# A state-space mixer and a ternary feed-forward on one core: eight additions to the running sum placed singly in eight quarters, where they stood in pairs in four

## The chip, the cores and the metric

The kernel runs on one core of a Trainium2 chip. The metric is the device time of one execution in microseconds (us), the median over several executions. The core has five engines that each run their own program in order and meet at semaphores: TensorE (PE in the profile; PEld are its weight loads), VectorE (DVE), ScalarE (ACT), GpSimd (POOL) and SyncE (SP), which issues the transfers.

## The reference

Input `x` is 4 x 256 x 512. A layer norm of it feeds two branches, and both are added to `x`:

```python
xn = _layernorm(x, axis=-1)
x = x + mixer(xn, in_proj_w, conv_w, conv_b, dt_bias, A_log, D, norm_w, out_proj_w) + ffn(xn, w_gate, w_up, w_down)

# mixer (128 heads of 64, 8 groups of 16 heads, states of 128, chunks of 128 tokens)
gate, hBC, dt = split(xn @ in_proj_w.T)
hBC = silu(causal_conv_of_4_taps(hBC) + conv_b)          # -> hs, B, C
Y = (C B^T, masked by the decays of dt and A) (hs * dt) + hs * D
g = Y * silu(gate)
per group of 1024 channels: g * rsqrt(mean(g * g) + eps) * norm_w
return g @ out_proj_w.T

# ffn: weights rounded to -1, 0, 1 times their mean absolute value
return (gate * up) @ down.T
```

The norm of a group is one factor per token, so a group's share of the output projection can be summed up first and scaled afterwards.

## The kernel before, in words

A prologue computes the layer norm, the feed-forward and the decays; `acc`, 8 tiles of 128 tokens by 512, then holds `x` plus the feed-forward. The mixer adds its eight groups to `acc` one after the other. Groups 1 to 7 are alike; on VectorE, ScalarE and GpSimd they are a loop, on TensorE the same program is written out group by group.

A group has 18 weight tiles (B, C, then x and gate in turn for eight pairs of heads) and each tile is used on two halves of the 1024 tokens: 36 quarters. In each quarter `project` (L796) makes 12 matmuls of 128 x 512 into one of three PSUM banks. Tiles with an even number, from tile 2 on, are x tiles, and odd ones gate tiles, so the quarters go x, x, gate, gate; quarters 16 and 17, 20 and 21, 24 and 25 belong to x tiles, the rest of 16 to 27 to gate tiles. A matmul is recorded as computing in a few shapes; all are float32 or its rounded form.

The work on a unit (a pair of heads on half of the tokens; unit `u`, 16 in a group) is spread over the quarters behind its projection, by tables of offsets: `unit_at(t, 8)`, `unit_at(t, 9)`, `unit_at(t, 11)` and `unit_at(t, 12)` give the unit that an engine treats in quarter `t`, one every second quarter. Each engine's order is written out by hand in its own `group`:

- TensorE, quarter `t`: `project`; `project_out` (L858 to L860, a tile of the output projection of an earlier pair of heads); in odd quarters `y_of` (L810, L814), which waits until `gate_y` of the unit before has read the only bank for y; in even quarters `transpose_x` (L825), which waits until `times_dt` (L1060) of the unit before has read its bank.
- VectorE, quarter `t`: in odd quarters `times_dt`; in even quarters `gate_y` (L1070, then L1074, which multiplies y with the gate, writes `zs` and lets `y_of` go on); then `gate_half` (L1053) in a gate quarter or three taps of the convolution (L1022) in an x quarter, and the `silu` (L1042) of an x quarter one quarter later; then `gather` (L1102, L1105), which takes a tile of the output projection out of PSUM and copies it to `acc_g` or adds it there; then the additions that this case is about; then in quarters 7, 15, 23 and 31 `split_out` (L1089, two operations).
- ScalarE makes the first tap (L929), the tanh (L921), the decays of a unit (L944, L950, L954, in two halves), the high parts of the gated unit (L965) and its squares (L970).
- GpSimd multiplies the decays with C B^T (L1190, two products a unit, `dec`), makes the low parts of weights (L1180) and of the gated unit (L1199), and sums the squares (L1205), for which a later `silu` waits because both use `xs`.

A tile of a group's output is whole when 32 gathers are done (`gather` 24 + k completes tile k; gather 31 stands in quarter 18 of the next group). `add_group(g, k)` (L1118) multiplies tile k of `acc_g` with the norm factor and adds it to `acc`. It waits for the factor and for gather 24 + k, and the `gather` that writes tile k of the next group (from quarter 20 on) waits for it. Both its inputs lie in SBUF, as do those of L1042 and L1089; L1053, L1060, L1070, L1074, L1102 and L1105 take one from PSUM.

Of the kernel before, what the change touches and what calls it, by code (L numbers as in the profile page):

```python
# [65 lines left out]
def kind(t):  # L66

    tile, n = t // 2, t % 2
    if tile < 2:
        return tile, n, t  # L70
    return tile, n, (4 + (tile - 2) + n if tile % 2 == 0 else None)


def unit_at(t, offset):

    for late in (0, 1):
        x = t - offset + late * QUARTERS
        if x >= 0 and x % 2 == 0 and x // 2 < UNITS:
            return late, x // 2
    return None  # L80
# [571 lines left out]
def mixer(nc, ps, xn_hi, xn_lo, acc, c_tok, dt_tok, d0_tok, mask, ident, ones1, w_raw, w_hi, w_lo, par,  # L652
          s_wraw, s_whi, s_wlo, w_in, w_out, decays, out):
    with ExitStack() as ctx:
# [83 lines left out]
        with nc.Block() as block:  # L738
# [274 lines left out]
            def _(dve):  # L1013
                def other_taps(g, t):
                    tile, _, c = kind(t)
                    dve.wait_ge(s_conv, g * CONVS + c + 1)
                    for d in range(1, TAPS):

                        if d >= 2:
                            dve.wait_ge(s_tap, g * 2 * CONVS + 2 * c + d - 1)  # L1020
                        cur = taps_view(conv(g, c), d, S)
                        tap = dve.scalar_tensor_tensor(out=cur, in0=taps_view(ps[:, t % 3, :], 0, S - d),  # L1022
                                                       scalar=par[:, tile, 3 - d:4 - d], in1=cur,
                                                       op0=ALU.mult, op1=ALU.add)
                        tap.then_inc(s_tap if d < TAPS - 1 else s_pfree, 1)

                def silu(g, t):

                    tile, n, c = kind(t)
                    i = TANH.index(t)  # L1030
                    dve.wait_ge(s_tanh, g * QUARTERS + i + 1)
                    if tile >= 2:

                        u = tile - 2 + n
                        if 4 <= u < 6:
                            dve.wait_ge(s_g, g * UNITS + u - 3)
                        elif u >= 6:
                            dve.wait_ge(s_ssq, g * 14 + u - 5)
                        else:
                            wait(dve, s_ssq, (g - 1) * 14 + u + 11)  # L1040
                    dst = bs if tile == 0 else cs if tile == 1 else xs[:, (tile - 2) // 2 % 2, :]
                    dve.scalar_tensor_tensor(out=dst[:, n * HT:(n + 1) * HT], in0=th[:, i % 2, :], scalar=1.0,  # L1042
                                             in1=conv(g, c), op0=ALU.add, op1=ALU.mult).then_inc(s_silu, 1)

                def gate_half(g, t):
                    tile, n, _ = kind(t)
                    j = (tile - 3) // 2
                    i = TANH.index(t)
                    dve.wait_ge(s_tanh, g * QUARTERS + i + 1)
                    before = g * UNITS + 2 * (j - 2) + n + 1  # L1050
                    wait(dve, s_glo, before)
                    wait(dve, s_sq, before)
                    dve.scalar_tensor_tensor(out=zs[:, j % 2, n * HT:(n + 1) * HT], in0=th[:, i % 2, :],  # L1053
                                             scalar=1.0, in1=ps[:, t % 3, :], op0=ALU.add,
                                             op1=ALU.mult).then_inc(s_pfree, 1)

                def times_dt(g, u):
                    j, n = u // 2, u % 2
                    dve.wait_ge(s_xt, g * UNITS + u + 1)
                    dve.tensor_tensor(xdt[:, u % 2, :, :, :],  # L1060
                                      ps[:, BANK_X, :].rearrange("p (c e f) -> p c e f", c=4, e=2),
                                      dt_g[:, 4 * n:4 * n + 4, 2 * j:2 * j + 2].unsqueeze(3)
                                      .to_broadcast([P, 4, 2, HP]), ALU.mult).then_inc(s_xdt, 1)

                def gate_y(g, u):
                    j, n = u // 2, u % 2
                    dve.wait_ge(s_y, g * UNITS + u + 1)
                    x = xs[:, j % 2, n * HT:(n + 1) * HT]
                    z = zs[:, j % 2, n * HT:(n + 1) * HT]
                    dve.scalar_tensor_tensor(out=y_bank, in0=x, scalar=par[:, 2 * j + 2, 5:6], in1=y_bank,  # L1070
                                             op0=ALU.mult, op1=ALU.add).then_inc(s_dx, 1)
                    dve.wait_ge(s_pfree, g * QUARTERS + 4 * (j + 1) + 2 + n + 1)
                    dve.wait_ge(s_dx, g * UNITS + u + 1)
                    dve.tensor_tensor(z, z, y_bank, ALU.mult).then_inc(s_g, 1)  # L1074
# [33 lines left out]
                def mean_square(g):  # L1108

                    dve.wait_ge(s_sum, g + 1)  # L1110
                    wait(dve, s_r, g)
                    dve.tensor_scalar(mean[:, :], ps[:, BANK_BC, 3 * P:3 * P + TT], 1.0 / GROUP_W, 16 * EPS,
                                      ALU.mult, ALU.add).then_inc(s_mean, 1)

                def add_group(g, t):
                    dve.wait_ge(s_r, g + 1)
                    dve.wait_ge(s_o_dve, g * OPS + 24 + t + 1)
                    dve.scalar_tensor_tensor(out=acc[:, t, :], in0=acc_g[:, t, :], scalar=rg[:, t:t + 1],  # L1118
                                             in1=acc[:, t, :], op0=ALU.mult, op1=ALU.add).then_inc(s_add, 1)

                def slices(g):

                    wait(dve, s_exp, g * 2 * UNITS)
                    wait(dve, s_xdt, g * UNITS)
                    if isinstance(g, int):
                        heads = slice(g * HG, (g + 1) * HG)
                    else:
                        heads = bass.ds(g * HG, HG)
                    dve.tensor_copy(c_g[:, :, :], c_tok[:, :, heads]).then_inc(s_slices, 1)
                    dve.tensor_copy(dt_g[:, :, :], dt_tok[:, :, heads]).then_inc(s_slices, 1)  # L1130
                    dve.tensor_copy(d0_g[:, :, :], d0_tok[:, :, heads]).then_inc(s_slices, 1)

                def group(g, new, late):
                    for t in range(QUARTERS if new else 20):
                        at = unit_at(t, 9)
                        if at and (late if at[0] else new):
                            times_dt(g - at[0], at[1])
                        at = unit_at(t, 12)
                        if at and (late if at[0] else new):
                            gate_y(g - at[0], at[1])  # L1140
                        if new:
                            if kind(t)[2] is None:
                                gate_half(g, t)
                            else:
                                other_taps(g, t)
                            if t and kind(t - 1)[2] is not None:
                                silu(g, t - 1)
                            if t == 5:
                                slices(g)
                        if t == 11 and not new:  # L1150
                            mean_square(g - 1)
                        at = out_at(t, new)
                        if at and (late if at[0] else new):
                            gather(g - at[0], at[1], last=not new)
                        if new and 5 <= t < 9:
                            mask_b_c(g, t - 5)
                        if new and late and t == 8:
                            mean_square(g - 1)
                        if new and late and t in (17, 19, 21, 23):
                            add_group(g - 1, t - 17)  # L1160
                            add_group(g - 1, t - 16)
                        if not new and 12 <= t < 16:
                            add_group(g - 1, 2 * (t - 12))
                            if t < 15:
                                add_group(g - 1, 2 * (t - 12) + 1)
                        for p in range(4):
                            if t == 15 + 8 * p - (QUARTERS if p == 3 else 0) and (late if p == 3 else new):
                                split_out(g - (p == 3), p)

                group(0, True, False)  # L1170
                with dve.Fori(1, G) as g:
                    group(g, True, True)
# [122 lines left out]
```

## Time and profile before

| what | value |
|---|---|
| time, median of 3 runs | 1690.75 us (1690.69 to 1690.83) |
| the profiled execution itself | 1689.1 us, its span 1687.4 us |
| granted TensorE clock over the span | 0.995 |
| TensorE matmuls, weight loads | 96%, 74% busy |
| VectorE, ScalarE, GpSimd | 76%, 70%, 63% busy |
| mean HBM traffic | 81 GB/s |
| additions (L1118) | 64, of which 56 in groups 1 to 7 |

The span is the stretch from the first to the last instruction of one profiled execution. Shares are averages over the whole span; which engine holds up which, and where in a group, stands only in the waits and in the order of time. The granted clock is a share of full speed, 2.4 GHz; 0.5 is the lower level of 1.2 GHz. A quarter of a group is met in the order of time at the first L796 of each twelve matmuls.

### The profile page before, as it was taken

What the parts mean: (1) busy time and instruction counts of PE and PEld (TensorE: products, weight loads), DVE (VectorE), ACT (ScalarE), POOL (GpSimd) and SP (SyncE); (2) the same over time, 40 slices, a digit from 0 to 9 for tenths busy, and PEclk for the clock granted to TensorE, in tenths of its full rate; (3) what the DMA queues carried; (4) which work ended last, traced back from release to release, by engine and by line L of the source; (5) the groups of instructions that cost most, each with busy time, mean ns of one, the idle gap of its engine ahead of it and who ended that gap; (6) DMA issues with size and microseconds to landing.
All of it is one profiled execution on the core that took longest, in us unless ns stands there. A gap on an engine that the chain in (4) does not pass through costs nothing.

```text
span 1687.4 us, 27976 instructions
## 1 busy us (share of the span) xinstructions
PE 1622.3 (96%) x8436; PEld 1256.1 (74%) x8436; DVE 1277.2 (76%) x1801; ACT 1175.6 (70%) x2876; POOL 1062.7 (63%) x686
## 2 busy tenths in 40 slices
PE   7999999999999999999999999999999999999997
PEld 5777777777677777777677777777677777777676
DVE  7962777777878687777878687777878687777876
ACT  5411798858786778858786777858786777858784
POOL 1900487746686577746686577746686577746685
PEclk9999999999999999999999999999999999999999
DMA  7000332223232222222222222223232222223221
GB/s 270 2 24 1 101 106 89 76 70 95 82 95 77 64 88 88 77 71 93 84 93 76 65 88 88 77 69 95 82 95 76 64 89 88 77 70 95 81 83 64
DMA packets 65601, 137.86 MB, mean 82 GB/s; under 512 B 5312, under 2 KB 5312, under 8 KB 65440
## 3 DMA queue, kind: packets, MB, share of 16 engines
q1 hardware_dynamic: 65440, 135.98, 25.3%
q8 instruction: 68, 1.11, 0.3%
q14 instruction: 93, 0.76, 0.1%
HBM read 133.34 MB, written 2.62 MB: 81 GB/s over the span
## 4 chain that ended last, share of the span: by engine, by line
PE 64%; DVE 15%; ACT 4%; issue 4%; POOL 2%; DVEq 1%; ACTq 0%; POOLq 0%
PE ps L796 37%; DVE acc L1118 6%; PE ps L810 5%; PE ps L860 5%; PE ps L859 5%; PE ps L858 5%; PE ps L825 2%; PE ps L814 2%; DVE cv L1022 2%; POOL ssq L1205 1%; DVE zs L1074 1%; ACT dec L944 1%; DVE ps L1070 1%; ACT cv L929 1%; PE ps L867 1%
## 5 line engine op out<-in xcount | busy, mean ns | idle before, releaser
L1190 POOL TENSOR_TENSOR dec<-dec,cb 128x768 f32<-128x768 f32 x256 | 491.3, 1919 | 265.0 <-ACT dec L954 263.6
L1022 DVE SCALAR_TENSOR_TENSOR cv<-ps,par,cv 128x510 f32<-128x510 f32 (+2 forms) x456 | 340.3, 746 | 152.9 <-ACT cv L929 142.1
L796 PE MATMUL ps<-xn_hi,w_hi 128*128 128x512 f32 x1152 | 343.3, 420 | 1.1 <-PEq L248 1.1
L944 ACT ACTIVATE dec<-c_row,c_g 128x128 f32<-128x128 f32 x1024 | 324.5, 390 | 0.0
L796 PE MATMUL ps<-xn_lo,w_hi 128*128 128x512 f32 x1152 | 317.0, 397 | 0.0
L796 PE MATMUL ps<-xn_hi,w_lo 128*128 128x512 f32 x1152 | 315.9, 396 | 0.0
L1199 POOL TENSOR_TENSOR g_lo<-zs,g_hi 128x512 fp32r<-128x512 f32 x128 | 171.8, 1342 | 183.9 <-ACT g_hi L965 183.9
L796 PEld LDWEIGHTS ps<-xn_hi,w_lo 128*128 128x128 f32 x1152 | 217.3, 189 | 53.3
L796 PEld LDWEIGHTS ps<-xn_lo,w_hi 128*128 128x128 f32 x1152 | 217.6, 189 | 52.6
L796 PEld LDWEIGHTS ps<-xn_hi,w_hi 128*128 128x128 f32 x1152 | 197.9, 190 | 50.5 <-issue 21.5
L1180 POOL TENSOR_TENSOR w_lo<-w_raw,w_hi 128x512 fp32r<-128x512 f32 x143 | 205.3, 1436 | 43.1 <-ACT w_hi L902 43.1
L929 ACT ACTIVATE cv<-ps,par 128x512 f32<-128x512 f32 x152 | 117.3, 772 | 154.4 <-PE ps L796 129.0
L858 PE MATMUL ps<-wo_hi,g_hi 128*128 128x512 f32 x512 | 201.8, 394 | 1.1 <-DVE acc_g L1102 1.1
L860 PE MATMUL ps<-wo_hi,g_lo 128*128 128x512 f32 x512 | 202.5, 396 | 0.0
L859 PE MATMUL ps<-wo_lo,g_hi 128*128 128x512 f32 x512 | 201.1, 393 | 0.0
L810 PE MATMUL ps<-dec,xdt 128*64 128x256 f32 x1024 | 162.4, 396 | 33.4 <-DVE zs L1074 30.9
L965 ACT ACTIVATE g_hi<-zs 128x512 fp32r<-128x512 f32 x128 | 80.3, 627 | 161.1 <-DVE zs L1074 160.6
L1042 DVE SCALAR_TENSOR_TENSOR xs<-th,cv 128x512 f32<-128x512 f32 x124 | 95.0, 766 | 115.2 <-POOL ssq L1205 115.2
L950 ACT ACTIVATE dec<-c_row,d_g 128x128 f32<-128x128 f32 x512 | 174.7, 389 | 0.0
L954 ACT ACTIVATE dec<-dec 128x512 f32<-128x512 f32 x256 | 158.2, 618 | 0.0
L1205 POOL TENSOR_TENSOR ssq<-ssq,xs 128x512 f32<-128x512 f32 x112 | 148.6, 1327 | 0.0
L1105 DVE TENSOR_TENSOR acc_g<-acc_g,ps 128x512 f32<-128x512 f32 x192 | 130.5, 680 | 6.5 <-PE ps L860 5.8
(142 smaller groups left out, 2415.3 us busy)
## 6 DMA issues: line engine op xcount, KB each, us to landing
c_row<-decays SPq DMA_DIRECT2D x128, 512.0 KB, 3.8
w_raw<-w_in SPq DMA_DIRECT2D x146, 260.0 KB, 2.7
wo_raw<-w_out SPq DMA_DIRECT2D x32, 513.0 KB, 3.6
raw_g<-w_gate SPq DMA_DIRECT2D x4, 688.0 KB, 10.1
raw_u<-w_up SPq DMA_DIRECT2D x4, 688.0 KB, 14.3
raw_d<-w_down SPq DMA_DIRECT2D x3, 768.0 KB, 17.7
acc<-x SPq DMA_DIRECT2D x4, 512.0 KB, 5.3
out<-acc SPq DMA_DIRECT2D x8, 256.0 KB, 2.0
```

Of the source, the lines that this page charges most:

```text
L796: mm = pe.matmul(ps[:, t % 3, :], w[:, tile % 2, k, :], v[:, k, n * HT:(n + 1) * HT], start=(w is w_hi and v is xn_hi and k == 0), stop=(w ...
L810: pe.matmul(y_bank[e * HP:(e + 1) * HP, b * S:(b + 1) * S], xdt[:, u % 2, 2 * b, e, :], dec[:, u % 2, 2 * b + e, 0:2, :], start=True, stop ...
L858: pe.matmul(ps[:, bank, :], a, wo_hi[:, p % 2, k, :], start=(k == 0), stop=False)
L859: pe.matmul(ps[:, bank, :], a, wo_lo[:, p % 2, k, :], start=False, stop=False)
L860: mm = pe.matmul(ps[:, bank, :], b, wo_hi[:, p % 2, k, :], start=False, stop=(k == 1))
L944: down = act.activation(dec[:, u % 2, 2 * b + e, 2 * z, :], c_row[:, u % 2, e, c:c + P], ACT.Relu, bias=c_g[:, t, h:h + 1], scale=-1.0)
L950: act.activation(dec[:, u % 2, 2 * b + e, 1, :], c_row[:, u % 2, e, b * S + P:(b + 1) * S], ACT.Exp, bias=d0_g[:, 2 * n + b, h:h + 1])
L1022: tap = dve.scalar_tensor_tensor(out=cur, in0=taps_view(ps[:, t % 3, :], 0, S - d), scalar=par[:, tile, 3 - d:4 - d], in1=cur, op0=ALU.mul ...
L1180: pool.tensor_tensor(w_lo[:, a % 2, :, :], w_raw[:, a % 2, 0:HID].rearrange("p (k f) -> p k f", k=KC), w_hi[:, a % 2, :, :].bitcast(F32), ...
L1190: pool.tensor_tensor(v, v, cb[:, 2 * n + b, :, :].rearrange("p c l -> p (c l)") .unsqueeze(1).to_broadcast([P, 2, 3 * P]), ALU.mult).then_ ...
L1199: pool.tensor_tensor(g_lo[:, p % 2, j % 2, span], zs[:, j % 2, span], g_hi[:, p % 2, j % 2, span].bitcast(F32), ALU.subtract).then_inc(s_g ...
L1205: pool.tensor_tensor(ssq[:, span], ssq[:, span], xs[:, j % 2, span], ALU.add).then_inc(s_ssq, 1)
```

## The change

The condition that places the additions in VectorE's order becomes another one. In groups 1 to 7, quarters 17, 19, 21 and 23 had two additions each; now quarters 17 to 24 have one each, in the same order of tiles, each at the same place within its quarter. The last pass (the group that is not new) keeps its own order, and no other engine's program changes.

```diff
@@ -1156,9 +1156,8 @@
                             mask_b_c(g, t - 5)
                         if new and late and t == 8:
                             mean_square(g - 1)
-                        if new and late and t in (17, 19, 21, 23):
+                        if new and late and 17 <= t < 25:
                             add_group(g - 1, t - 17)
-                            add_group(g - 1, t - 16)
                         if not new and 12 <= t < 16:
                             add_group(g - 1, 2 * (t - 12))
                             if t < 15:
```

## Rows read from the trace of the kernel before

**Rows 1.** Waits of TensorE, 320 to 1645 us: who waited for whom, total, times, longest.
```profile
PE ps L810 <- DVE zs L1074: 30.1, 21, 2.2
```

**Rows 2.** TensorE in order of time, group 1: start, us, what, idle before and releaser.
```profile
423.69 0.60 PE L825 MATMUL ps<-ident,xs 128*128 128x128 f32 x4
...
429.87 1.20 PE L796 MATMUL ps<-xn_hi,w_hi 128*128 128x512 f32 x4
...
440.77 0.65 PE L810 MATMUL ps<-dec,xdt 128*64 128x256 f32 x4 [1.80 <-DVE zs L1074]
...
442.22 1.20 PE L796 MATMUL ps<-xn_hi,w_hi 128*128 128x512 f32 x4
...
453.94 0.65 PE L810 MATMUL ps<-dec,xdt 128*64 128x256 f32 x4 [2.22 <-DVE zs L1074]
...
455.39 1.20 PE L796 MATMUL ps<-xn_hi,w_hi 128*128 128x512 f32 x4
...
465.87 1.20 PE L796 MATMUL ps<-xn_hi,w_hi 128*128 128x512 f32 x4
```

**Rows 3.** VectorE in order of time, group 1, quarters 17 to 24.
```profile
412.32 4.11 DVE L1118 SCALAR_TENSOR_TENSOR acc<-acc_g,rg,acc 128x512 f32<-128x512 f32 x2
416.35 0.74 DVE L1070 SCALAR_TENSOR_TENSOR ps<-xs,par,ps 128x512 f32<-128x512 f32 x1
...
421.19 0.69 DVE L1042 SCALAR_TENSOR_TENSOR xs<-th,cv 128x512 f32<-128x512 f32 x1 [2.71 <-POOL ssq L1205]
...
423.59 3.01 DVE L1118 SCALAR_TENSOR_TENSOR acc<-acc_g,rg,acc 128x512 f32<-128x512 f32 x2
426.53 0.74 DVE L1070 SCALAR_TENSOR_TENSOR ps<-xs,par,ps 128x512 f32<-128x512 f32 x1
...
432.30 2.31 DVE L1022 SCALAR_TENSOR_TENSOR cv<-ps,par,cv 128x510 f32<-128x510 f32 x3 [0.82 <-ACT cv L929]
...
435.73 3.53 DVE L1118 SCALAR_TENSOR_TENSOR acc<-acc_g,rg,acc 128x512 f32<-128x512 f32 x2
439.18 0.74 DVE L1070 SCALAR_TENSOR_TENSOR ps<-xs,par,ps 128x512 f32<-128x512 f32 x1
...
447.01 4.09 DVE L1118 SCALAR_TENSOR_TENSOR acc<-acc_g,rg,acc 128x512 f32<-128x512 f32 x2
451.02 1.40 DVE L1089 SCALAR_TENSOR_TENSOR wo_lo<-wo_raw,wo_hi 128x512 fp32r<-128x512 f32 x2
452.35 0.74 DVE L1070 SCALAR_TENSOR_TENSOR ps<-xs,par,ps 128x512 f32<-128x512 f32 x1
```

**Rows 4.** GpSimd in order of time, group 1, quarters 17 to 23.
```profile
412.33 1.85 POOL L1190 TENSOR_TENSOR dec<-dec,cb 128x768 f32<-128x768 f32 x1 [2.28 <-ACT dec L954]
414.15 1.73 POOL L1180 TENSOR_TENSOR w_lo<-w_raw,w_hi 128x512 fp32r<-128x512 f32 x1
...
421.42 2.17 POOL L1190 TENSOR_TENSOR dec<-dec,cb 128x768 f32<-128x768 f32 x1 [0.27 <-ACT dec L954]
424.18 1.87 POOL L1190 TENSOR_TENSOR dec<-dec,cb 128x768 f32<-128x768 f32 x1 [0.59 <-ACT dec L954]
...
430.11 1.30 POOL L1205 TENSOR_TENSOR ssq<-ssq,xs 128x512 f32<-128x512 f32 x1
...
435.15 1.86 POOL L1190 TENSOR_TENSOR dec<-dec,cb 128x768 f32<-128x768 f32 x1 [1.61 <-ACT dec L954]
```

**Rows 5.** All of L1089 in the span: shortest, median and longest in ns, first and last start.
```profile
L1089 DVE SCALAR_TENSOR_TENSOR wo_lo<-wo_raw,wo_hi x64: 737/1341/2342, 219.9 to 1658.1; 128x512 fp32r<-128x512 f32 x64
```

**Rows 6.** L1118 in groups 3 and 4, one row each, columns as in rows 5.
```profile
L1118 DVE SCALAR_TENSOR_TENSOR acc<-acc_g,rg,acc x8: 749/1795/2414, 790.4 to 827.4; 128x512 f32<-128x512 f32 x8
...
L1118 DVE SCALAR_TENSOR_TENSOR acc<-acc_g,rg,acc x8: 743/1797/2409, 981.0 to 1018.0; 128x512 f32<-128x512 f32 x8
```

**Rows 7.** 832.4 to 836 us: length, then PE, PEld, DVE, ACT, POOL busy, granted clock, DMA.
```profile
832.40:836.00 3.60, 3.60 (x20) 2.54 (x17) 2.91 (x5) 3.60 (x11) 3.01 (x3) 0.53 0.87 325
```

## The prediction

> **What bounds the kernel now.** I read the waits of TensorE first, then the order of time of each engine through one group, then the rows that repeat from group to group. TensorE runs nearly without a stop, so only its stops can be won. In the seven middle groups almost all of its waiting has one form: the y matmuls (L810) wait for `zs` of L1074, the second half of `gate_y`, 30.1 us in 21 waits, three a group [rows 1]. I name stretches by quarter (0 to 35 in a group) and work in group 1, whose times the rows give. In order of time `y_of` waits 1.80 us in quarter 23 and 2.22 us in quarter 25 [rows 2]; what is left of 30.1 / 7 = 4.30 is 0.28 in quarter 19. The pace says the same: quarters 22 and 23 take 442.22 - 429.87 = 12.35 us, quarters 24 and 25 13.17, and quarters 26 and 27, where nobody waits, 10.48 [rows 2]. So 1.87 + 2.69, with the 0.28 some 4.85 us a group, is all that can be won there.
>
> Why `gate_y` is late stands on VectorE: before each late `gate_y` (L1070 at 416.35, 439.18, 452.35) lies a pair of additions into `acc` (L1118) [rows 3]. The four pairs take 4.11, 3.01, 3.53 and 4.09 us [rows 3], 14.74 together, where one addition alone needs 0.74 [rows 6]. The rest is waiting inside the instruction: the first pair starts at 412.32 with POOL's product (L1190, 412.33 for 1.85 us), and POOL's L1180 follows at 414.15 and lasts to 415.88 [rows 4]; VectorE goes on at 416.35, 0.47 us after that. Each of the pair's additions sat behind one POOL instruction. So an addition costs some 0.66 us (start to start, 0.08 less than it shows) when POOL is idle, and else it lasts until the POOL instruction ends, plus 0.47.
>
> **The change part by part.** Nothing is removed or added: eight additions a group before and after, no DMA, no other engine's program. Moved are additions 1, 3, 5 and 7, each from the end of an odd quarter to the end of the next even one, past that quarter's `gate_y` (and 7 past nothing that TensorE waits for soon). Addition 2m stays where it was; no operation of VectorE has more additions ahead of it than before, and each `gate_y` of quarters 18 to 24 has one fewer. No new wait can block: the sum that `gather` (L1102) overwrites from quarter 20 on is added three quarters before or more, and gather 31 (quarter 18) precedes addition 7. Queued behind the moved additions are `times_dt`, `gate_half` or the taps of the next odd quarter. The first in danger is the transposition of quarter 20, which needs `times_dt(5)`: it starts at 423.69 [rows 2].
>
> Now VectorE's order of time, with offsets from each `gate_y` (start of L1070 as zero). ACT and POOL are idle until `gate_y` comes, so their work moves with it. Behind a `gate_y` in front of a gate quarter the silu waits for POOL's sum of squares and starts at +4.84 (421.19 less 416.35) [rows 3]; POOL's two products end at 423.59 and 426.05 [rows 4], that is +7.24 and +9.70. Behind a `gate_y` in front of an x quarter, POOL's L1205 ends at 431.41 [rows 4], +4.88 from 426.53, and its second product at 437.01 [rows 4], +10.48; the second taps can start at 432.30 [rows 3], +5.77. Plain operations are 0.60 apart: four of them fill 421.19 to 423.59 [rows 3]. Three taps take 2.23.
>
> Quarter 17: addition 0 at 412.32 waits as today to the product's end (414.18) and frees VectorE at 414.65. `gate_y(3)` starts there instead of at 416.35.
> Quarters 18, 19: silu at 414.65 + 4.84 = 419.49, gather, addition 1 at 420.69; POOL's product ends at 421.89, so it frees VectorE at 422.36. Two operations, addition 2 at 423.56; the second product ends at 424.35, free at 424.82. `gate_y(4)` at 424.82, not 426.53. (`times_dt(5)` ends near 423.04; the transposition, 0.28 earlier than now, wants it at 423.41: cover of under 0.4 us, the next thing late.)
> Quarters 20, 21: taps and one gather, addition 3 at 424.82 + 3.67 + 0.60 = 429.09, L1205 ends at 429.70, free at 430.17. `times_dt`, second taps at 430.78 (the 0.82 us of idleness ahead of 432.30 [rows 3] is filled), silu 433.01, gather, addition 4 at 434.21; the product ends at 435.30, free at 435.8. `gate_y(5)` at 435.8, not 439.18.
> Quarters 22, 23: silu 440.6, addition 5 at 441.8, product ends at 443.0, free at 443.5; three operations, addition 6 at 445.3, which ends behind the product at 445.45, free at 445.9.
> Then `split_out`, two operations of L1089, which today start at 451.02 and leave VectorE in 1.33 us, with POOL idle [rows 3]. Now L1180 stands ahead of them as it does of the second of each pair today. L1089 too pays elsewhere: it lasts 0.74, in the median 1.34, and up to 2.34 us [rows 5]. So the first sits until 447.2 + 0.47 and the second takes 0.66: `gate_y(6)` at 448.3, not 452.35.
>
> The sum for `gate_y(6)`: additions 0 to 6 take 10.3 us in place of 14.4 for all eight (start to start), 0.9 us of idleness is filled, `split_out` pays 1.1 more: **4.05 us earlier**. `y_of(7)` follows `gate_y(6)` by 1.59 us (452.35 to 453.94 [rows 2, 3]) and would start at 449.9. TensorE itself would be there at 453.94 - 2.22 - 1.87 - 0.28 - 0.47 (what of the 2.69 is not the wait, mostly quarter 24) = 449.1, with no wait in quarter 23 (`gate_y(5)` releases at 435.8 + 1.59 = 437.4, wanted at 440.77 - 1.80 - 0.28 = 438.7). A wait of about 0.8 us is left in quarter 25, and the group is 4.05 us shorter. Addition 7 then stands ahead of `gate_y(7)`: it starts at 448.3 + 4.27, is freed by L1205 at 453.65, and with the taps, silu and gather behind it `gate_y(7)` starts near 457.7 and releases near 459.3, where TensorE wants it at 449.9 + 10.48 = 460.4. Seven groups: 7 x 4.05 = **28.3 us**. Group 0 and the tail, which the condition leaves alone: nothing.
>
> The Trainium skill (SBUF — State Buffer, Who interferes with whom) has the mechanism: a VectorE instruction with two SBUF inputs and a GpSimd instruction that reads SBUF exclude one another for the whole instruction. It adds that whichever starts first gets the port. Taken literally, the addition of 412.32 would have won against 412.33 and cost 0.74; the trace has it losing, at a difference of 0.01 us that may be none. What it would make of the sum is the second rival below.
>
> The second term is the granted clock. After the stop in quarter 25 of group 3 the clock is at the lower level, 1.2 GHz: 0.53 granted over the 3.6 us from 832.4 [rows 7]; three more such stretches lie behind quarter 25 of groups 4, 6 and 7 (of the four, one row stands). The additions of group 3 start 981.0 - 790.4 = 190.6 us ahead of those of group 4, and from group 1 to group 3 it is 378.1, 189.05 a group [rows 3, 6]: 1.55 us each, 6.2 in four. They follow stops of 2.2 us, in four of seven groups; the stops of 1.80 in quarter 23 were never followed by one. With nothing above 0.8 us left I take all four as gone; if they stay, the forecast is 6.2 higher. Sum: 28.3 + 6.2 = 34.5, from the profiled execution's own 1689.1 to 1654.6. The median is 1690.75, 1.65 above the profiled execution, about one more such stretch; without them both should come out the same, so I predict 1654.6.
>
> **The rivals.**
> *Only one addition's worth.* Each of the seven additions ahead of `gate_y(6)` costs the mean of today, 14.74 / 8 = 1.84, and the silus wait as long as before. Then `gate_y(6)` is earlier by one addition, TensorE arrives early in quarter 25 and waits there longer, and the low clock stays: 7 x 1.84 = 12.9, 1676.2. For it: every addition but one now waits for POOL. Against it: the additions start later within POOL's instructions than today. Chance 0.13.
> *No wait left.* Where addition and product start together VectorE wins, as the silu of 421.19 does against the product of 421.42, which takes 2.17 in place of 1.85 [rows 3, 4]. Addition 0 is then 1.7 us cheaper, all behind it moves up, and `gate_y(6)` is released by 448.2, before TensorE wants it; the same if L1089 slips in ahead of L1180. Then the whole 4.85 comes: 34.0 + 6.2, 1648.9. The rule of the first start (the Trainium skill, SBUF — State Buffer, Who interferes with whom) would give this case. Chance 0.20.
> *Slower: single additions fall in step with POOL.* Each start coincides with the start of a product, as 412.32 does, and costs 2.34 where the second of a pair costs 1.7. Seven of them take 16.4; with 1.1 more for `split_out` and 0.9 of idleness filled, `gate_y(6)` comes 16.4 + 1.1 - 0.9 - 14.7 = 1.9 us later and TensorE stops longer in quarter 25: +13, 1702. It decides from 2.1 us an addition on. Against it: the silu before each moved addition is tied to POOL's L1205, so the addition starts at least 1 us after the product could. Chance 0.04.
> *Nothing moves.* Another releaser of `y_of` (POOL's second product) ends as late as `gate_y` did. But it ends at 437.01 for the y matmuls of 440.77 [rows 2, 4]. Chance 0.03: 1689.
>
> **How the numbers follow.** Forecast 0.60: 1654.6, with its own range 1649 to 1663 (low clock kept: 1660.8). With the two rivals below and above: 1646 to 1668 leaves out the third case (0.13), the slower and the idle one, 0.20. A measurement of this kernel tells about 0.2% (3.4 us) from no change. Faster 0.60 + 0.20 + 0.13 = 0.93, same 0.03, slower 0.04.
>
> **What would show it.** In the changed kernel's trace: `y_of` no longer waits in quarters 19 and 23, and waits well under 1 us in quarter 25; single additions last from 0.7 to 2.4 us, addition 6 under 1.2; the first L1089 of quarter 23 lasts about 1.8 us behind L1180; no window at half the granted clock outside start and end; additions of neighbouring groups start about 185.0 us apart. A period of 187 would mean the first rival, 184.2 the second. It is wrong if the transpositions of quarters 20 and 24 wait for `times_dt` by more than the 0.8 us that is spare, or if POOL, held up by the additions, delivers `dec` later than `gate_y` delivers `zs`.

## The result and the profile after

| | before | after |
|---|---|---|
| median | 1690.72 us (1690.12 to 1690.83) | 1657.98 us (1656.82 to 1661.12) |
| profiled execution | 1689.1, span 1687.4 | 1661.12, span 1659.4 |
| ratio | | 0.9814, 95% interval 0.9802 to 0.9826 |
| distance from group to group | 189.05 (190.6 with a low-clock stretch) | 185.45 in every group |

The changed kernel is 1.9% faster, 32.7 us in the median. The lines after the edit stand one up in its source: L1189, L1179, L1198 and L1204 are what L1190, L1180, L1199 and L1205 were. The first view is that of TensorE's waits in the middle groups, the counterpart of [rows 1]; columns are total us, times, longest.

```profile
PE ps L810 <- DVE zs L1074: 5.4, 7, 0.8
PE ps L835 <- DVE cb L1082: 4.6, 7, 0.7
PE ps L825 <- DVE xdt L1060: 2.0, 7, 0.3
```

Between 320 us and the last pass, 21 waits for `gate_y` with 30.1 us have become 7 with 5.4, one a group. The wait of L835 is of quarter 6 and was there before. That of L825, the transpositions, is new. In TensorE's order of time, group 1, both that lie in the changed stretch show:

```profile
446.23 0.63 PE L825 MATMUL ps<-ident,xs 128*128 128x128 f32 x4 [0.27 <-DVE xdt L1060]
...
451.82 0.65 PE L810 MATMUL ps<-dec,xdt 128*64 128x256 f32 x4 [0.77 <-DVE zs L1074]
```

They are of quarters 24 and 25; nothing waits in 19 to 23, where 440.77 had waited 1.80 [rows 2]. VectorE in order of time, the same group, answers to [rows 3]; this group starts 1.5 us later in this execution.

```profile
413.82 2.41 DVE L1118 SCALAR_TENSOR_TENSOR acc<-acc_g,rg,acc 128x512 f32<-128x512 f32 x1
416.16 0.74 DVE L1070 SCALAR_TENSOR_TENSOR ps<-xs,par,ps 128x512 f32<-128x512 f32 x1
...
422.20 1.77 DVE L1118 SCALAR_TENSOR_TENSOR acc<-acc_g,rg,acc 128x512 f32<-128x512 f32 x1
...
425.09 1.30 DVE L1118 SCALAR_TENSOR_TENSOR acc<-acc_g,rg,acc 128x512 f32<-128x512 f32 x1
426.32 0.74 DVE L1070 SCALAR_TENSOR_TENSOR ps<-xs,par,ps 128x512 f32<-128x512 f32 x1
...
430.59 1.16 DVE L1118 SCALAR_TENSOR_TENSOR acc<-acc_g,rg,acc 128x512 f32<-128x512 f32 x1
431.67 0.68 DVE L1060 TENSOR_TENSOR xdt<-ps,dt_g 128x512 f32<-128x512 f32 x1
432.27 2.30 DVE L1022 SCALAR_TENSOR_TENSOR cv<-ps,par,cv 128x510 f32<-128x510 f32 x3
...
435.68 1.74 DVE L1118 SCALAR_TENSOR_TENSOR acc<-acc_g,rg,acc 128x512 f32<-128x512 f32 x1
437.35 0.74 DVE L1070 SCALAR_TENSOR_TENSOR ps<-xs,par,ps 128x512 f32<-128x512 f32 x1
438.54 0.69 DVE L1074 TENSOR_TENSOR zs<-zs,ps 128x512 f32<-128x512 f32 x1 [0.46 <-DVE ps L1070]
...
443.74 1.74 DVE L1118 SCALAR_TENSOR_TENSOR acc<-acc_g,rg,acc 128x512 f32<-128x512 f32 x1
445.41 0.68 DVE L1060 TENSOR_TENSOR xdt<-ps,dt_g 128x512 f32<-128x512 f32 x1
...
447.20 0.73 DVE L1118 SCALAR_TENSOR_TENSOR acc<-acc_g,rg,acc 128x512 f32<-128x512 f32 x1
447.86 2.44 DVE L1089 SCALAR_TENSOR_TENSOR wo_lo<-wo_raw,wo_hi 128x512 fp32r<-128x512 f32 x2
450.23 0.74 DVE L1070 SCALAR_TENSOR_TENSOR ps<-xs,par,ps 128x512 f32<-128x512 f32 x1
```

Counted from addition 0, the four `gate_y` start at 2.34, 12.50, 23.53 and 36.41 us; before, at 4.03, 14.21, 26.86 and 40.03 [rows 3]. The last one carries the group: 3.62 us earlier, and the group is 3.6 us shorter. The 0.82 us of idleness ahead of the second taps is filled (432.27 follows without a gap). The pair L1089 went from 1.40 to 2.44 us [rows 3]; POOL in order of time shows what it met:

```profile
447.33 1.76 POOL L1179 TENSOR_TENSOR w_lo<-w_raw,w_hi 128x512 fp32r<-128x512 f32 x1
```

**Where the 32.7 us went.** Seven groups of 189.05 - 185.45 = 3.60 give 25.2. The rest, 7.5 us, I put down to the granted clock. In the profiled execution of after it is low in two stretches, one in the prologue, one in the tail, none in the groups; the last microseconds, low in both kernels, are left aside (columns as in [rows 7]):

```profile
96.20:99.80 3.60, 3.60 (x10) 2.78 (x10) 3.50 (x5) 0.00 (x0) 0.00 (x0) 0.53 0.00 0
1635.60:1639.20 3.60, 3.60 (x14) 2.64 (x11) 1.68 (x3) 1.15 (x2) 2.69 (x3) 0.53 0.00 0
```

So the two profiled executions differ by only 28.0 us of span: 25.2 from the waits, 6.2 from four stretches gone, less about 3.1 for two new ones outside the groups, an estimate at the same 1.55 each. The other three executions of after had a mean granted clock of 1.0 and 1656.8 to 1658.1 us; the median therefore has none of the stretches, while the median before was 1.6 us above its profiled execution. The 25.2 and the 6.2 us are read from traces; the last 1.3 us fits the clock of executions that left none, and is not shown.

### The profile page after: what moved, and what is told of

The parts are those of the page before. It is cut to its first block, busy times and chain, and to the rows that moved or that the text cites. A ratio compares the mean times of both kernels' runs of the same rounds, so it can differ in the third digit from the quotient of the medians.

```text
span 1659.4 us, 27976 instructions
## 1 busy us (share of the span) xinstructions
PE 1616.7 (97%) x8436; PEld 1253.4 (76%) x8436; DVE 1264.2 (76%) x1801; ACT 1174.6 (71%) x2876; POOL 1065.4 (64%) x686
## 4 chain that ended last, share of the span: by engine, by line
PE 62%; DVE 16%; issue 5%; POOL 4%; ACT 3%; DVEq 1%; POOLq 0%; ACTq 0%
PE ps L796 35%; PE ps L860 5%; PE ps L859 5%; PE ps L858 5%; PE ps L810 5%; DVE acc L1118 5%; DVE cv L1022 3%; PE ps L825 2%; PE ps L814 2%; POOL ssq L1204 2%; DVE wo_lo L1089 1%; DVE ps L1070 1%; DVE zs L1074 1%; POOL dec L1189 1%; DVE acc_g L1102 1%
## 5 line engine op out<-in xcount | busy, mean ns | idle before, releaser
L1189 POOL TENSOR_TENSOR dec<-dec,cb 128x768 f32<-128x768 f32 x256 | 494.4, 1931 | 257.3 <-ACT dec L954 254.4
L1198 POOL TENSOR_TENSOR g_lo<-zs,g_hi 128x512 fp32r<-128x512 f32 x128 | 171.9, 1343 | 158.1 <-ACT g_hi L965 158.1
L1179 POOL TENSOR_TENSOR w_lo<-w_raw,w_hi 128x512 fp32r<-128x512 f32 x143 | 205.5, 1437 | 43.0 <-ACT w_hi L902 43.0
L1204 POOL TENSOR_TENSOR ssq<-ssq,xs 128x512 f32<-128x512 f32 x112 | 148.2, 1323 | 0.0
```

The source lines that it names most:

```text
L1179: pool.tensor_tensor(w_lo[:, a % 2, :, :], w_raw[:, a % 2, 0:HID].rearrange("p (k f) -> p k f", k=KC), w_hi[:, a % 2, :, :].bitcast(F32), ...
L1189: pool.tensor_tensor(v, v, cb[:, 2 * n + b, :, :].rearrange("p c l -> p (c l)") .unsqueeze(1).to_broadcast([P, 2, 3 * P]), ALU.mult).then_ ...
L1198: pool.tensor_tensor(g_lo[:, p % 2, j % 2, span], zs[:, j % 2, span], g_hi[:, p % 2, j % 2, span].bitcast(F32), ALU.subtract).then_inc(s_g ...
L1204: pool.tensor_tensor(ssq[:, span], ssq[:, span], xs[:, j % 2, span], ALU.add).then_inc(s_ssq, 1)
```

## The experiments

The theory: an addition (two inputs in SBUF) cannot run beside a POOL instruction; it waits inside itself for the one under way; so VectorE reaches `gate_y` late, and `gate_y(6)` sets the group. Group periods below are the distances of the first matmul of quarter 0 from group to group, six in each trace. Times are medians of four or five executions, but those of e1 to e5 and e8 are of a single one, so their evidence is the trace.

| run | additions of groups 1 to 7 | period, us | TensorE's waits in quarters 17 to 28, us | time, us |
|---|---|---|---|---|
| before | pairs 17, 19, 21, 23 | 189.05 | 0.29, 1.79, 0.15, 2.23 | 1690.7 |
| after | 17 to 24 | 185.45 | 0.29, 0.77 | 1658.0 |
| e1_narrow | pairs, 8 columns | 184.4 | 0.19 | 1649.5 |
| e4_pairs_sbuf | pairs 17, 19, and 21, 23 ahead of gather | 188.96 | 0.29, 2.27, 1.58 | 1682.8 |
| e5_pairs_psum | the same, an input in PSUM | 185.6 | 0.29, 0.90 | 1660.3 |
| e2_last_pair | pairs 17, 19, 21, then 23, 24 | 188.4 | 0.29, 1.80, 0.15, 1.56 | 1680.0 |
| e3_first_pairs | 17 to 22, pair 23 | 186.1 | 0.29, 1.43 | 1662.7 |
| e8_sixth_later | 17 to 22, pair 24 | 187.45, twice 186.3 | 0.28, 0.10, 0.89, 1.04 | 1668.3 |
| e6_early | 11 to 18 | 187.65 | 0.35, 1.81, 1.03 | 1672.8 |
| e7_late | 19 to 26 | 185.0 | 0.63 | 1656.6 |
| e9_one_later | 18 to 25 | 186.0 | 0.28, 0.42, 0.41, 0.15 | 1662.7 |
| e10_after | 17 to 24 again | 185.45 | 0.29, 0.76 | 1659.5 |
| e11_last_in_27 | 19 to 25, 27 | 184.2 | none | 1650.7 |

**Does the addition compute, or wait?**

```diff
-                            add_group(g - 1, t - 17)
-                            add_group(g - 1, t - 16)
+                            add_group(g - 1, t - 17, 8)      # acc[:, t, 0:8]
+                            add_group(g - 1, t - 16, 8)
```

> The kernel before (pairs in quarters 17, 19, 21, 23), but the additions of groups 1 to 7 cover 8 of the 512 columns; so seven groups' shares are left out of the rest of acc. Theory (each addition waits for the POOL instruction under way, then runs): the execution shrinks from 0.66 us to under 0.1, the waiting stays, so a pair in quarter 17 still lasts some 3.2 us (1.85 behind L1190, 1.3 behind L1180) in place of 4.11, and the mean addition is still above 1 us. Rival (an addition is long because of what it computes, POOL has no part): all 8-column additions last under 0.15 us, a pair 0.2, and TensorE's y matmuls wait nowhere in quarters 19 to 25.

The run leaves 504 of the 512 columns of these sums out. VectorE and POOL in order of time, group 1, quarter 17:

```profile
411.18 3.12 DVE L1118 SCALAR_TENSOR_TENSOR acc<-acc_g,rg,acc 128x8 f32<-128x8 f32 x2
414.22 0.74 DVE L1070 SCALAR_TENSOR_TENSOR ps<-xs,par,ps 128x512 f32<-128x512 f32 x1
```

```profile
411.19 1.85 POOL L1190 TENSOR_TENSOR dec<-dec,cb 128x768 f32<-128x768 f32 x1 [2.30 <-ACT dec L954]
412.99 1.29 POOL L1180 TENSOR_TENSOR w_lo<-w_raw,w_hi 128x512 fp32r<-128x512 f32 x1
```

Two additions of 8 columns last 3.12 us, and VectorE goes on at 414.22, just before L1180 ends at 414.28. The mean of the 56 is 1.18 us. They compute next to nothing and wait as before, so the rival falls. L1180 now takes 1.29 in place of 1.73 [rows 4]: the 0.44 us was an addition holding POOL up in turn. The waiting alone costs TensorE little, though: 0.19 us in quarter 25. It took waiting and 0.6 us of execution, eight times, to use up the slack.

**Is it the second input in SBUF?** The control and the test differ in one operand.

```diff
 # both: pairs of quarters 21 and 23 in front of that quarter's gather
-    in1=acc[:, t, :]                     # control
+    in1=ps[:, OUT_BANKS[o % 2], :]       # test: the bank that the gather reads next
```

> Control for the next one: the kernel before, with the pairs of quarters 21 and 23 ahead of the gather of their quarter in place of behind it. Every theory: as before within 3 us, 1688 to 1693, group period 188.5 to 189.5 us, additions of 1.7 to 2.4 us in these pairs.

> As the control, but the four additions of quarters 21 and 23 take their second operand from the PSUM bank of that quarter's gather in place of acc (so acc is wrong in four tiles; size and count are the same). Theory (two SBUF inputs exclude a POOL instruction): these four last 0.75 us each whatever POOL does, the pair of quarter 21 ends 2 us earlier, the wait of 1.8 us in quarter 23 goes; in quarter 23 split_out (two SBUF inputs) meets POOL's L1190 and L1180 instead and gives some 2 us back; group period about 186.4, time 1668 to 1674. Rival (length is not POOL's doing): they last as in the control, time as in the control.

L1118 in group 2 of the test (shortest, median, longest in ns), first the four additions that kept both inputs in SBUF, then the four that did not; below, VectorE's order in quarter 23 of group 1, and what POOL did meanwhile. POOL's lines have other numbers in this source: L1194 is the product, L1190 before.

```profile
L1118 DVE SCALAR_TENSOR_TENSOR acc<-acc_g,rg,acc x4: 746/2056/2409, 597.6 to 609.5; 128x512 f32<-128x512 f32 x4
L1118 DVE SCALAR_TENSOR_TENSOR acc<-acc_g,rg,ps x4: 739/740/745, 620.4 to 630.2; 128x512 f32<-128x512 f32 x4
```

```profile
443.96 1.40 DVE L1118 SCALAR_TENSOR_TENSOR acc<-acc_g,rg,ps 128x512 f32<-128x512 f32 x2
...
445.88 2.77 DVE L1089 SCALAR_TENSOR_TENSOR wo_lo<-wo_raw,wo_hi 128x512 fp32r<-128x512 f32 x2
```

```profile
444.55 1.84 POOL L1194 TENSOR_TENSOR dec<-dec,cb 128x768 f32<-128x768 f32 x1 [0.60 <-ACT dec L954]
```

With one input in PSUM each of the 28 additions takes 0.74 us, also while POOL's product runs. The wait in quarter 23 is gone and the period falls by 3.4 us, and `split_out`, not touched, goes from 1.84 us in the control (1.40 in the kernel before) to 2.77: it now comes while POOL still works, and waits itself. The period (185.6) is 0.8 better than I expected, and the time, 1660.3, lies below the 1668 to 1674 I gave. This shows the mechanism. The time of the control was missed too. It is 1682.8, not 1688 or more, though its period of 188.96 was as expected. The gather now stands behind the pair, so `project_out` waits 2.27 us in quarter 23, where the y matmuls had waited, and in quarter 25 they wait only 1.58. Its four low-clock stretches lie between these two waits (TensorE in order of time and the window of the first):

```profile
438.47 0.80 PE L858 MATMUL ps<-wo_hi,g_hi 128*128 128x512 f32 x1 [2.27 <-DVE acc_g L1102]
...
452.43 0.65 PE L810 MATMUL ps<-dec,xdt 128*64 128x256 f32 x4 [0.32 <-DVE zs L1074]
```

```profile
438.40:441.80 3.40, 3.33 (x8) 2.12 (x10) 1.97 (x4) 1.90 (x5) 1.19 (x1) 0.50 0.31 78
```

In group 1, with the stretch, the second wait is 0.32 us, in group 2, without it, 1.58, and both groups last 188.96: the slow matmuls used up time that TensorE would have waited. The 6.2 us that four stretches cost in the kernel before are not lost here.

**Which addition is worth what?** Two halves of the change.

```diff
 # e2_last_pair
-    if new and late and t in (17, 19, 21, 23):
+    if new and late and t in (17, 19, 21):      # pairs; then one each in 23 and 24
 # e3_first_pairs
+    if new and late and 17 <= t < 23:           # one each; then the pair 6, 7 in 23
```

> The kernel before with its last pair alone split: additions 6 and 7 in quarters 23 and 24, pairs kept in 17, 19 and 21. Theory (what counts is when gate_y(6) starts, and split_out in quarter 23 takes over the place of addition 7 behind POOL's L1180): the wait of 1.80 us in quarter 23 stays, gate_y(6) comes only 0.67 us earlier, group period 189.05 - 0.67 = 188.4; about 4.7 us in seven groups, 1684 to 1688. Rival (each pair split is worth a quarter of the whole gain): period 188.15, 8 us, 1682, and a wait in quarter 25 shorter by 0.9 us.

> The complement: additions 0 to 5 single in quarters 17 to 22 as in the kernel after, 6 and 7 a pair in quarter 23. Theory: addition 7 waits for L1180 in the place of the first L1089, which then runs free, so gate_y(6) is one free operation (0.67 us) later than in the kernel after: wait in quarter 25 of 1.45 us in place of 0.77, group period 186.1, time 1661 to 1665. Rival (three quarters of the gain): period 186.35 with waits of 0.5 us or more back in quarter 23.

Both periods came out to a tenth (188.4 and 186.1), with the waits as forecast. Splitting the last pair alone brings 0.65 us a group, splitting the three before it 2.95. (The time of the first, 1680.0, is below its range because the low-clock stretches are gone as well, though a wait of 1.80 us is left; I had kept them.) A pair is not worth a fixed sum: `gate_y(6)` gains what is no longer in front of it, and `split_out` takes the place of an addition that leaves quarter 23.

> The kernel after with addition 6 moved from quarter 23 to 24 (in front of 7). Theory: the first L1089 takes its place and runs free, the second waits for L1180; gate_y(6) comes 0.66 us earlier, the wait of 0.77 us in quarter 25 shrinks to 0.1, group period 184.8, some 4.5 us off the kernel after: 1652 to 1655. Rival (what is left in quarter 25 is set by the two L1089 and L1180 alone): wait and period as in the kernel after, 185.45.

```diff
-    if new and late and 17 <= t < 25:
+    if new and late and 17 <= t < 25 and t != 23:   # 6 goes in front of 7, in 24
```

TensorE in order of time, group 2, and VectorE where the second wait comes from:

```profile
642.86 0.63 PE L825 MATMUL ps<-ident,xs 128*128 128x128 f32 x4 [0.89 <-DVE xdt L1060]
...
647.33 0.50 PE L858 MATMUL ps<-wo_hi,g_hi 128*128 128x512 f32 x1 [1.04 <-DVE acc_g L1102]
```

```profile
639.78 2.34 DVE L1118 SCALAR_TENSOR_TENSOR acc<-acc_g,rg,acc 128x512 f32<-128x512 f32 x1
642.04 0.68 DVE L1060 TENSOR_TENSOR xdt<-ps,dt_g 128x512 f32<-128x512 f32 x1
...
644.85 1.82 DVE L1042 SCALAR_TENSOR_TENSOR xs<-th,cv 128x512 f32<-128x512 f32 x1
```

Half of this was right: quarter 25 waits 0.10 us, as forecast. But the second addition of quarter 24 starts while POOL's product runs and lasts 2.34 us, and `times_dt(8)` (642.04), then a silu that itself meets L1181, the counterpart of L1180 (1.82), then the gather come late. The expectation followed `gate_y` alone; with new waits of 0.89 and 1.04 us the period is 2 us above that of the kernel after, and the time, 1668.3, 13 us above the forecast.

Groups 3, 5 and 7 of the same trace lack the second of these waits, and the periods that groups 3 and 5 open are 186.3 us. There the silu goes ahead of POOL, at the same recorded distance. POOL beside the silu above (group 2), then the silu and POOL in group 3:

```profile
644.84 1.29 POOL L1181 TENSOR_TENSOR w_lo<-w_raw,w_hi 128x512 fp32r<-128x512 f32 x1
```

```profile
832.30 0.68 DVE L1042 SCALAR_TENSOR_TENSOR xs<-th,cv 128x512 f32<-128x512 f32 x1
```

```profile
832.29 1.84 POOL L1181 TENSOR_TENSOR w_lo<-w_raw,w_hi 128x512 fp32r<-128x512 f32 x1
```

In both groups POOL is recorded 0.01 us ahead. In one VectorE waits and loses 1.14 us, in the other POOL waits and nobody is late: a near-tie decides over 1.1 us a group, and the recorded starts do not tell which way it goes.

**Where should they stand?** Three shifts of the same eight additions.

```diff
-    if new and late and 17 <= t < 25:
+    if new and late and 11 <= t < 19:    # e6_early;  19 <= t < 27: e7_late;  18 <= t < 26: e9_one_later
                                         # each with add_group(g - 1, t - 11), - 19 or - 18
```

> The kernel after, with the eight single additions in quarters 11 to 18 in place of 17 to 24: same eight instructions, but there VectorE idles ahead of the taps, which wait for TensorE's projection. Theory: they fill idle time, TensorE waits for gate_y nowhere in quarters 19 to 25, the group period falls from 185.45 to about 184.1, 7 x 1.3 = 9 us less than the kernel after: 1649. Rival (any eight additions cost TensorE the same few us wherever they stand, since each blocks POOL's work on dec as well): period 185.4 or more, 1657 or more.

> The kernel after, its eight single additions two quarters later, 19 to 26 (addition k directly in front of the gather that overwrites its tile). Theory: TensorE leaves VectorE more room there (two quarters take 10.48 us, against 9.08 in quarters 12 to 19), and gate_y(6) has five additions ahead of it in place of seven: no wait for gate_y in quarters 19 to 25, at most 0.3 us in 27, group period 184.1 to 184.4, time 1648 to 1652. Rival (the lateness only moves along with the additions): a wait of 0.8 us or more for gate_y(7) in quarter 27, period 185 or more, 1656 or more.

> The eight single additions in quarters 18 to 25, one later than in the kernel after and one earlier than in the run in 19 to 26. Theory (order of time worked out as in the prediction): gate_y(6) has six additions ahead of it and starts 2.7 us earlier than in the kernel after, so nothing waits in quarter 25; times_dt(7) comes 2.8 us earlier, so no wait in quarter 24; no addition stands in quarter 26 ahead of times_dt(9), so the wait of 0.63 us in quarter 28 that 19 to 26 has is gone too. Group period 184.1 to 184.2, TensorE's own pace; 9 us off the kernel after on the same chip, 1648 to 1651. Rival (some wait of 0.6 to 0.9 us always turns up, as each shift so far has shown): period 184.7 to 185.4, 1653 to 1657.

> The changed kernel once more, on the same chip as the run in quarters 18 to 25. All theories: 1657 to 1659, group period 185.45, waits of 0.28 us (quarter 24) and 0.77 us (quarter 25).

`e6_early` refuted my theory of the idle places: period 187.65 and 1672.8 us, worse than after. VectorE's order in quarters 15 and 16 of group 1:

```profile
402.61 1.37 DVE L1118 SCALAR_TENSOR_TENSOR acc<-acc_g,rg,acc 128x512 f32<-128x512 f32 x1
403.90 3.00 DVE L1089 SCALAR_TENSOR_TENSOR wo_lo<-wo_raw,wo_hi 128x512 fp32r<-128x512 f32 x2
406.82 0.74 DVE L1070 SCALAR_TENSOR_TENSOR ps<-xs,par,ps 128x512 f32<-128x512 f32 x1
```

Additions do not stand in the gaps but at the ends of quarters, and here two quarters of TensorE take 9.08 us (4.65 and 4.43), not 10.48, and another `split_out` lies among them. `gate_y` is then late for quarters 17 and 19 (0.35 and 1.81 us), and the transpositions of quarter 20 wait 1.03 us.

`e7_late` kept half of its promise: no wait for `gate_y`, but 0.63 us for the transpositions of quarter 28. Its time missed the 1648 to 1652: 1656.6, with a ratio of 0.9798 (0.9782 to 0.9815), which cannot be told from the kernel after.

`e9_one_later` refuted the hand-worked order: period 186.0, against 185.45 in the kernel after, and 1662.7 us; its five executions, 1661.5 to 1664.4, all lie above the four of the kernel after on the same chip, 1657.2 to 1661.0. With no addition in quarter 17, `gate_y(3)` comes 2.3 us earlier than in the kernel after, counted from where addition 0 stood. VectorE and POOL there, group 1:

```profile
411.52 0.75 DVE L1070 SCALAR_TENSOR_TENSOR ps<-xs,par,ps 128x512 f32<-128x512 f32 x1
...
417.19 2.30 DVE L1042 SCALAR_TENSOR_TENSOR xs<-th,cv 128x512 f32<-128x512 f32 x1 [3.53 <-POOL ssq L1204]
```

```profile
411.53 1.86 POOL L1189 TENSOR_TENSOR dec<-dec,cb 128x768 f32<-128x768 f32 x1 [2.29 <-ACT dec L954]
413.34 1.31 POOL L1179 TENSOR_TENSOR w_lo<-w_raw,w_hi 128x512 fp32r<-128x512 f32 x1
414.59 1.32 POOL L1198 TENSOR_TENSOR g_lo<-zs,g_hi 128x512 fp32r<-128x512 f32 x1
415.84 1.32 POOL L1204 TENSOR_TENSOR ssq<-ssq,xs 128x512 f32<-128x512 f32 x1
417.09 1.85 POOL L1189 TENSOR_TENSOR dec<-dec,cb 128x768 f32<-128x768 f32 x1
```

That early, POOL is no longer idle when `gate_y` comes: five instructions stand in a row, the sum of squares ends at 417.16, so the silu starts 5.67 us behind `gate_y` (L1070) in place of 4.84, and the next product has started by then. The silu, also of two SBUF inputs, lasts 2.30 us instead of 0.69. `gate_y(6)` then starts only 0.36 us earlier than in the kernel after, counted from a matmul of quarter 6, where I had worked out 2.7, and the y matmuls of quarters 25 and 27 wait 0.42 and 0.41 us. My rule that POOL's work moves with `gate_y` holds only while POOL waits for it. The kernel after repeated its period on this chip; its 1659.5 us are 0.5 above what I had expected.

**The wait that was left.** In the order of time of `e7_late` the last addition stands in front of `times_dt(9)`:

```profile
462.25 1.75 DVE L1118 SCALAR_TENSOR_TENSOR acc<-acc_g,rg,acc 128x512 f32<-128x512 f32 x1
463.92 0.68 DVE L1060 TENSOR_TENSOR xdt<-ps,dt_g 128x512 f32<-128x512 f32 x1
```

```diff
+    if new and late and t == 27:
+        add_group(g - 1, 7)              # in front of gather, behind gate_half
     at = out_at(t, new)
     ...
+    if new and late and 19 <= t < 26:    # additions 0 to 6, as in e7_late
+        add_group(g - 1, t - 19)
```

> The run with the additions in quarters 19 to 26, its last addition moved from the end of quarter 26 into quarter 27, behind gate_half and in front of the gather that overwrites its tile. There the only wait left was 0.63 us of the transpositions of quarter 28, for times_dt(9), which stood behind that addition (23.77 to 25.43 us on its clock). Theory: times_dt(9) comes 1.66 us earlier, that wait goes, the addition itself meets no POOL instruction and nobody waits for it; group period 184.1 to 184.2, 0.9 below the run in 19 to 26, time 1648 to 1652. Rival (as with 18 to 25, moving one addition shifts POOL's work and a lock with a silu or a taps group makes another wait): period 184.7 or more, 1655 or more.

```profile
462.61 0.68 DVE L1060 TENSOR_TENSOR xdt<-ps,dt_g 128x512 f32<-128x512 f32 x1
...
463.81 0.74 DVE L1118 SCALAR_TENSOR_TENSOR acc<-acc_g,rg,acc 128x512 f32<-128x512 f32 x1
```

The addition takes 0.74 us there, `times_dt(9)` comes first, and of all TensorE's waits of 0.15 us or more in the middle groups only that of quarter 6 is left. Period 184.2, median 1650.67 (1648.53 to 1651.12), ratio 0.9765 (0.9752 to 0.9779): below the interval of the kernel after (0.9816, 0.9801 to 0.9831, each against its own runs of the kernel before). It is the fastest complete version here.

## Why the prediction was right, and where it was off

- **What bounds**: right. The three waits a group for `gate_y` were the gain, and narrow additions, which leave only 0.19 us of them, give 184.4.
- **The cost of an addition** (0.66 us, or the end of the POOL instruction plus 0.47): right. Start to start, additions 0 to 6 take 2.34, 1.69, 1.23, 1.08, 1.67, 1.67 and 0.66 us, 10.3 together, as forecast. The experiments on what an addition computes (`e1_narrow`) and where its input lies (`e4_pairs_sbuf` against `e5_pairs_psum`) show the cause.
- **`split_out` meets L1180**: right. 447.86 to 450.23 is 2.37 us against 1.33, 1.04 more for 1.1 forecast.
- **`gate_y(6)` 4.05 us earlier**: mis-sized, 3.62. (The three terms printed beside it, 14.4 - 10.3 + 0.9 - 1.1, make 3.9; 4.05 is the difference of the two starts, 452.35 and 448.3.) The step that failed is `gate_y(5)` to the silu behind it. L1070 starts as forecast (23.53 us behind addition 0, forecast 23.5), but L1074 follows after 1.20 us, not 0.85. This delay of 0.35 us stands in every one of the seven groups at unit 5, in the kernel after and in the two runs that share its order up to quarter 22, and nowhere else. I did not find what it waits for, and no run was made for it.
- **Waits left**: 0.77 us in quarter 25 for about 0.8, with luck in the size. On the clock of the kernel before (1.51 us less), the y matmuls start at 450.3, not 449.9, and TensorE is there at 449.5, not 449.1; the two errors cancel. The next thing late was named for quarters 20 and 24; it came in 24 (0.28 us, `times_dt(7)` at 445.41 behind addition 5), not in 20. The sum had it at nothing, and 0.28 of TensorE's 0.4 us are that wait. It should cost nothing, since `gate_y(6)` makes TensorE wait behind it in any case; no run takes it away alone.
- **The clock**: right. No stretch is left in the groups. But stretches in the prologue and the tail, in one execution of four, were not foreseen.
- **The time**: 1654.6 forecast, 1658.0 measured; 7 x 0.45 = 3.1 of the 3.4 is the group period, 185.0 against 185.45. The rivals fell by their own signs: one addition's worth would have given 187.2, no wait left 184.2; `gate_y` was released earlier by 3.62 us, not by 1.84, and quarter 25 still waits. The tie at the start went to POOL in all seven groups, as before.
- **Ties**: that addition 0 would lose again rested on its having lost before, and nothing in the recorded starts would have said so. In the same trace of the kernel after, silus (also two SBUF inputs) recorded as far ahead of the same kind of product win. VectorE and POOL, group 2, behind the changed quarters:

```profile
667.70 0.69 DVE L1042 SCALAR_TENSOR_TENSOR xs<-th,cv 128x512 f32<-128x512 f32 x1 [2.94 <-POOL ssq L1204]
```

```profile
667.71 2.37 POOL L1189 TENSOR_TENSOR dec<-dec,cb 128x768 f32<-128x768 f32 x1
```

By the Trainium skill (SBUF — State Buffer, Who interferes with whom), the instruction that issues first gets the port. The recorded starts cannot be used for that at near-ties: addition 0 is recorded 0.01 us ahead of the product (413.82, and 412.32 against 412.33 before) and loses, the silu of 667.70 is recorded 0.01 us ahead and wins. What the section says of two SBUF inputs and of one agrees with the runs: up to 2.4 us with two, 0.74 with one, in all 28 additions of `e5_pairs_psum`.

## What to carry to other kernels

Before moving a VectorE instruction with two SBUF inputs, look at which GpSimd instruction is under way at the new place: its price here was the rest of that instruction plus 0.47 us, against 0.66 us with GpSimd idle, and what it saves, another of its kind may pay (`split_out` here). Where the two start within a few hundredths of a microsecond, count on either outcome. Follow every consumer behind the new place, not only the one that waits today: each of the three shifts of all eight additions here made another wait, and the one that worked came from reading the last wait left and moving the one addition in front of it. Work out the order on the assumption that the other engines move along only as far as they are idle.

## What the hardware showed beyond that

- Within the groups, low-clock stretches came behind stops of TensorE of 2.2 us (four of seven groups of the kernel before) and 2.3 us (four of seven of `e4_pairs_sbuf`), and behind none of 1.8 us or less in any run. That is no rule by the length of a stop: the three other groups of each had the same stops and no stretch, and in the tail of the kernel after one came behind stops of 1.46 and 0.80 us, 1.7 us apart. A stretch costs 1.55 us where TensorE runs on without a wait (190.6 against 189.05), and nothing where a wait comes soon behind it (188.96 with and without).
- The exclusion works both ways: POOL's L1180 lasts 1.29 us next to an addition of 8 columns and 1.73 next to one of 512, and its product lasts 2.37 us where a silu won and 1.85 alone.
- A delay of 0.35 us between two VectorE instructions, the same in all seven groups, came and went with the order of unrelated instructions ahead of it; its cause is open.
